# Cross attention: the row maxima of two steps turned, split and sent as one pair

## What was changed

The maxima of two steps, 2j and 2j+1, share one buffer of 32 columns; one turn makes 32 rows of them, one split takes 32 partitions, and two DMAs (32 rows of 128 bfloat16 each) write the guards of both steps. `load_guards` stands twice, on SyncE for the first pair and on ScalarE for all others. The turn and the split of pair j come in the odd step 2j-1, and its transfers are issued by ScalarE in that step after the first exponential and `take_u`; before, every step m had turn and split of m+2, and its transfers were issued after the second exponential.

```diff
-        row_max = m_.sb("row_max", [P, 2, HG, CH])
-        guard = m_.sb("guard", [HG * CH, 2, 2, P], BF16)
+        row_max = m_.sb("row_max", [P, 2, 2, HG, CH])
+        guard = m_.sb("guard", [2 * HG * CH, 2, 2, P], BF16)
...
-            def load_guard(m):
-                act.wait_ge(s["guard_done"], m + 1)
+            def load_guards(j):
+                act.wait_ge(s["guard_done"], j + 1)
+                n, g = divmod(2 * j, NG)
                 for k in range(2):
-                    nc.scalar.dma_start(q_aug[ROWS + k:ROWS + k + 1, m // NG % 2, m % NG].rearrange(
-                        "s h (c t) -> s (h c) t", t=P), guard[:, m % 2, k, :]).then_inc(guard_in[m % 2], 16)
+                    nc.scalar.dma_start(q_aug[ROWS + k:ROWS + k + 1, n % 2, g:g + 2].rearrange(
+                        "s g h t -> s (g h t)").rearrange("s (x t) -> s x t", t=P), guard[:, j % 2, k, :]
+                        ).then_inc(guard_in[j % 2], 16)
...
-            def turn(m):
-                pe.wait_ge(s["max_taken"], 4 * m + 4)
-                need(pe, s["guard_done"], m)
-                pe.transpose(turn_ps[0:HG * CH, 0:P], row_max[:, m % 2].rearrange("p h c -> p (h c)"),
+            def turn(j):
+                pe.wait_ge(s["max_taken"], 8 * j + 8)
+                need(pe, s["guard_done"], j)
+                pe.transpose(turn_ps[0:2 * HG * CH, 0:P], row_max[:, j % 2].rearrange("p g h c -> p (g h c)"),
                              ident[:, :]).then_inc(s["turned"], 1)
             def scores(m, x):
                 n, g = divmod(m, NG)
                 if x == 0:
-                    pe.wait_ge(guard_in[m % 2], 32 * (m // 2) + 32)
+                    pe.wait_ge(guard_in[m // 2 % 2], 32 * (m // 4) + 32)
...
-                            if step(m + 2):
-                                turn(m + 2)
+                            if m % 2 == 1 and step(m + 2):
+                                turn((m + 1) // 2)
...
-                        if x == 1 and step(m + 2):
-                            load_guard(m + 2)
+                        if x == 0 and m % 2 == 1 and step(m + 2):
+                            load_guards((m + 1) // 2)
...
-            def split(m):
-                dve.wait_ge(s["turned"], m + 1)
-                need(dve, guard_in[m % 2], 32 * (m // 2))
-                turned = turn_ps[0:HG * CH, 0:P]
-                nc.vector.tensor_copy(guard[:, m % 2, 0, :], turned).then_inc(s["guard_high"], 1)
+            def split(j):
+                dve.wait_ge(s["turned"], j + 1)
+                need(dve, guard_in[j % 2], 32 * (j // 2))
+                turned = turn_ps[0:2 * HG * CH, 0:P]
+                nc.vector.tensor_copy(guard[:, j % 2, 0, :], turned).then_inc(s["guard_high"], 1)
...
-                    if step(m + 2):
-                        split(m + 2)
+                    if m % 2 == 1 and step(m + 2):
+                        split((m + 1) // 2)
```

More of the change, by code:

```diff
@@ L910, in load_k @@
                     r0 += k * HD
-            def load_guard(m):
-                sp.wait_ge(s["guard_done"], m + 1)
+            def load_guards(j):
+                sp.wait_ge(s["guard_done"], j + 1)
+                n, g = divmod(2 * j, NG)
                 for k in range(2):
-                    sp.dma_start(q_aug[ROWS + k:ROWS + k + 1, m // NG % 2, m % NG].rearrange(
-                        "s h (c t) -> s (h c) t", t=P), guard[:, m % 2, k, :]).then_inc(guard_in[m % 2], 16)
+                    sp.dma_start(q_aug[ROWS + k:ROWS + k + 1, n % 2, g:g + 2].rearrange(
+                        "s g h t -> s (g h t)").rearrange("s (x t) -> s x t", t=P), guard[:, j % 2, k, :]
+                        ).then_inc(guard_in[j % 2], 16)
             def store_u(m):
@@ L1018, in _ @@
             store_parts(1)
-            load_guard(0)
             load_q(1, 0)
-            load_guard(1)
+            load_guards(0)
             load_q(1, 1)
@@ L1193, in project_last @@
                     pe.wait_ge(s["max_taken"], 4 * M)
-                    pe.wait_ge(s["guard_done"], M)
+                    pe.wait_ge(s["guard_done"], M // 2)
                 for k in range(NT):
@@ L1273, in _ @@
                     maxima(m, c)
-                if m >= 1:
-                    turn(m - 1)
+                if m == 1:
+                    turn(0)
             for c in range(KC):
@@ L1647, in maxima @@
                 dve.wait_ge(s["max_mm"], 4 * m + c + 1)
-                nc.vector.tensor_reduce(row_max[:, m % 2, :, c], mx_ps[:, c % 2, :, 0:CT], AX_X,
+                nc.vector.tensor_reduce(row_max[:, m // 2 % 2, m % 2, :, c], mx_ps[:, c % 2, :, 0:CT], AX_X,
                                         ALU.max).then_inc(s["max_taken"], 1)
-            def split(m):
-                dve.wait_ge(s["turned"], m + 1)
-                need(dve, guard_in[m % 2], 32 * (m // 2))
-                turned = turn_ps[0:HG * CH, 0:P]
-                nc.vector.tensor_copy(guard[:, m % 2, 0, :], turned).then_inc(s["guard_high"], 1)
-                dve.wait_ge(s["guard_high"], m + 1)
-                nc.vector.tensor_tensor(guard[:, m % 2, 1, :], turned, guard[:, m % 2, 0, :], ALU.subtract
+            def split(j):
[3 more added lines that the diff above has]
+                nc.vector.tensor_copy(guard[:, j % 2, 0, :], turned).then_inc(s["guard_high"], 1)
+                dve.wait_ge(s["guard_high"], j + 1)
+                nc.vector.tensor_tensor(guard[:, j % 2, 1, :], turned, guard[:, j % 2, 0, :], ALU.subtract
                                         ).then_inc(s["guard_done"], 1)
@@ L1699, in _ @@
                     third_part(1)
-                if m >= 1:
-                    split(m - 1)
+                if m == 1:
+                    split(0)
             for a in range(2):
```

## The computation

```python
def _L0_xattn_ref(x1, x2, Wq, bq, Wk, bk, Wv, bv, Wo, bo):   # DIM 256, 16 heads of 16
    q = x1 @ Wq.T + bq                                       # x1: 4 x 1024 x 256
    k = x2 @ Wk.T + bk                                       # x2: 4 x 77 x 256
    v = x2 @ Wv.T + bv
    ...                                                      # (split into heads)
    scale = 1.0 / jnp.sqrt(jnp.asarray(HEAD_DIM, dtype=q.dtype))
    scores = jnp.einsum('bhnd,bhmd->bhnm', q, k) * scale
    attn = jax.nn.softmax(scores, axis=-1)
    o = jnp.einsum('bhnm,bhmd->bhnd', attn, v)
    ...
    return o @ Wo.T + bo
...
x = _layernorm(x + _L0_xattn_ref(x, ctx_1024, ...), axis=-1)
```

## The kernel as it stood

| | before |
|---|---|
| time, median of 3 runs | 914.63 us (908.1 to 917.49) |
| profiled execution: its own time / span | 909.7 us / 907.6 us |
| TensorE matmul busy | 803.5 us (89%) |
| VectorE busy | 718.6 us (79%) |
| ScalarE busy | 575.2 us (63%) |
| GpSimd busy | 240.9 us (27%) |
| scores of the cross attention, L1167, TensorE | 41.0 us busy, 128 matmuls, 403 ns each |
| exponentials of the cross attention, L1382, ScalarE | 64.9 us busy, 64, 1014 ns each |
| row maxima, L1648, VectorE | 54.5 us busy, 128, 465 ns each |

### Profiler output for the unedited kernel

One profiled execution on the slowest core, in us unless ns is written; L12 is line 12 of the kernel. 1 busy time (PEld: TensorE's weight loads), 2 busy tenths in 40 slices (PEclk: granted clock), 3 DMA queues, 4 the chain that ended last, 5 costly groups with the idle time before them and its releaser, 6 DMA issues. The chain is left out here.

```text
span 907.6 us, 15876 instructions
## 1 busy us (share of the span) xinstructions
PE 803.5 (89%) x5384; PEld 363.3 (40%) x5384; DVE 718.6 (79%) x2018; ACT 575.2 (63%) x736; POOL 240.9 (27%) x285
## 2 busy tenths in 40 slices
PE   7958649999999999999999998889998988868695
PEld 4533213333333333333333342455454544443263
DVE  2869967899999999999999953565788675679797
ACT  2542236776766776676676668465687775549884
POOL 2000012122311222112311144422233321229066
PEclk9977758999999999999999999888899898979799
DMA  7566245221123221222221322787686664212023
GB/s 256 168 194 208 75 121 156 85 92 45 49 86 97 74 72 52 77 69 74 74 73 49 108 69 76 180 209 178 176 202 171 173 163 130 80 71 93 0 82 105
DMA packets 79514, 102.46 MB, mean 113 GB/s; under 512 B 26693, under 2 KB 57802, under 8 KB 76362
## 3 DMA queue, kind: packets, MB, share of 16 engines
q1 hardware_dynamic: 77514, 101.21, 38.0%
q10 hardware_dynamic: 1920, 0.25, 0.2%
HBM read 62.19 MB, written 34.54 MB: 107 GB/s over the span
## 5 line engine op out<-in xcount | busy, mean ns | idle before, releaser
L1329 ACT ACTIVATE tl_probs<-tl_scores_ps 128x1024 f32<-128x1024 f32 (+1 forms) x320 | 283.4, 939 | 148.0 <-PE tl_scores_ps L1085 147.8
L672 DVE CUSTOM_DVE_ANT_0 sa_unused<-sa_mx_ps,sa_mask 128x512 bf16<-128x512 f32 (+3 forms) x512 | 222.5, 485 | 26.8 <-PE sa_mx_ps L650 23.2
L650 PE MATMUL sa_mx_ps<-sa_k_aug,sa_q_aug 96*128 96x512 bf16 (+3 forms) x768 | 217.2, 343 | 23.8 <-DVE sa_part_max L672 11.9
L1085 PE MATMUL tl_scores_ps<-sa_q_aug,sa_k_aug 98*128 98x512 bf16 (+3 forms) x768 | 175.0, 330 | 9.8 <-SPq L855 6.2
L676 DVE TENSOR_REDUCE sa_part_max<-sa_mx_ps 128x1 f32<-128x512 f32 x256 | 164.3, 684 | 16.6 <-PE sa_mx_ps L650 15.8
L1539 POOL TENSOR_SCALAR_AFFINE_SELECT tl_probs<-tl_probs 128x512 f32<-128x512 f32 x128 | 79.6, 634 | 310.6 <-ACT tl_probs L1329 310.4
L1101 PE MATMUL tl_u_ps<-tl_probs,sa_v_aug 128*32 128x512 f32 (+3 forms) x1536 | 157.7, 498 | 1.0 <-POOL tl_probs L1539 0.7
L650 PEld LDWEIGHTS sa_mx_ps<-sa_k_aug,sa_q_aug 96*128 96x128 bf16 x768 | 66.6, 98 | 190.0 <-DVE sa_part_max L672 89.5
L1085 PEld LDWEIGHTS tl_scores_ps<-sa_q_aug,sa_k_aug 98*128 98x128 bf16 x768 | 67.6, 99 | 60.4 <-ACT tl_probs L1329 12.4
L1382 ACT ACTIVATE tl_probs<-tl_scores_ps 77x1024 f32<-77x1024 f32 x64 | 64.9, 1014 | 35.6 <-PE tl_scores_ps L1167 35.6
L1101 PEld LDWEIGHTS tl_u_ps<-tl_probs,sa_v_aug 128*32 128x32 f32 x1536 | 33.6, 108 | 65.6 <-issue 55.9
(11 more groups left out here) (171 smaller groups left out, 1038.8 us busy)
## 6 DMA issues: line engine op xcount, KB each, us to landing
u_self<-tl_u_sb SPq DMA_DIRECT2D x32, 256.0 KB, 2.2
q_parts<-pj_parts SPq DMA_DIRECT2D x8, 768.0 KB, 3.8
sa_q_aug<-q_parts SPq DMA_DIRECT2D x16, 384.0 KB
xq_parts<-tl_parts SPq DMA_DIRECT2D x8, 768.0 KB, 4.4
sa_q_aug<-xq_parts SPq DMA_DIRECT2D x16, 384.0 KB, 5.8
pj_xT<-in_xT SPq DMA_DIRECT2D x8, 512.0 KB, 5.1
sa_q_aug<-q_parts SPq DMA_DIRECT2D x16, 256.0 KB
residual<-in_x SPq DMA_DIRECT2D x8, 512.0 KB, 4.2
```

The lines of the kernel that those rows point to most:

```text
L650: mm = pe.matmul(self.mx_ps[:, at_bank % self.NMAX, at:at + w], self.q_aug[0:ROWS, g, h, c * P:(c + 1) * P], self.k_aug[0:ROWS, g, k0:k0 + ...
L672: last = nc.vector.tensor_tensor_reduce(self.unused[:, at_bank % self.NMAX, at:at + w], scores_in, self.mask[:, TH - w:TH], 1.0, -3.0e38, ...
L1085: mm = pe.matmul(scores_ps[:, x, y, at:at + w], k_self[0:ROWS + 2, g, kb * P:(kb + 1) * P], q_self[0:ROWS + 2, g, 2 * x + y, half * TH + q ...
L1329: nc.scalar.activation(probs[:, (g * NU + u) % NBUF, 2 * x:2 * x + 2, 0:w], scores_ps[:, x, :, 0:w], ACT.Exp, scale=QK_SCALE).then_inc(sel ...
```

## Expected

TensorE was taken to set the pace in the cross attention. 914.6 - 4.5 (turns) - 3 (guard waits saved) + 16 (new guard waits) = 923 us, taken as 920 because some waits overlap others; range 904 to 934.

## On the chip

Run time went up by 4.2%.

| | before | after |
|---|---|---|
| time, median | 916.06 us (908.1 to 918.43, 4 runs) | 953.7 us (947.36 to 959.21, 4 runs) |
| ratio after to before | | 1.0421 (95% interval 1.0376 to 1.0465) |
| profiled execution: time / span | 909.7 / 907.6 us | 947.36 / 945.3 us |
| TensorE matmul busy | 803.5 us | 819.8 us |
| TensorE idle, span less busy | 104.1 us | 125.5 us |

The kernel became 4.2% slower; the forecast was 920 us in a range of 904 to 934. Of the 37.7 us by which the profiled span grew, 21.4 are idle time of TensorE and 16.3 are matmuls that took longer, although 16 turns are gone.

What follows compares the result with a forecast made beforehand.

Steps and rivals of the forecast that it cites:

- 13 us more for guards: TensorE's waits for guards in the cross attention: 16 us added in first steps, perhaps 3 us saved in second steps.
- 4.5 us less matmul time: On TensorE's path in the cross attention, 16 turns of 0.28 us each go, 4.5 us.
- The side: Forecast 920 us against 914.6 before, slower; chances 0.37 slower by over 1%, 0.48 within 1%, 0.15 faster by over 1%.
- the first mechanism: The first step of each pair loses slack: its guard, formerly used in step m+2, is used at the head of m+1.
- The sum: Time before, less turns and saved guard waits, plus new waits: 914.6 - 4.5 - 3 + 16 = 923 us.
- the waits of first steps: TensorE waits for first-step guards: four short steps at 1.6 us and twelve long ones at 0.8 us, 16 us.
- just in time at the median of 2.9 us: In long odd steps the second transfer lands some 4.5 us after the turn; scores start 4.9 us after it.
- the issue of transfers had spare time: In the cross attention VectorE and the issue of transfers have spare time, so only what TensorE executes or waits for counts.
- The saving: Pairing removes 16 of 32 turns from TensorE's path, 0.28 us each, 4.5 us.
- the second step's guard: The guard of each pair's second step comes a step early, cutting perhaps 3 us from the 6.6 us of guard waits.

## Review

### Why the prediction was wrong

The main cause of the loss is the point in ScalarE's order at which the guards are sent, not the merging. With the kernel before changed in nothing but that point (the transfers of two steps issued together in the odd step, ahead of the second exponential; one turn, one split and two transfers for each step kept) the time was 947.8 us, 3.9% (3.5 to 4.3) above the kernel before; the full change took 953.7 us, 4.2% (3.8 to 4.7) above it. TensorE waits for guards that come late and for exponentials that are held up, and behind such waits its clock is lower.

In the profiled executions the span grew by 37.7 us. TensorE's waits for guards grew by 18.0 us (6.6 to 24.6), its waits for exponentials by 5.1 (5.0 to 10.1) and its matmul time by 16.3; its waits for row maxima fell by 1.8. The prediction had 13 us more for guards (16 lost, 3 saved), nothing for exponentials, and 4.5 us less matmul time. So the step that failed most is the matmul time, taken as unchanged but for the turns, which missed by 20.8 us; the other two terms missed by about 5 us each.

- **The side and the first mechanism were named, the size wasn't.** The forecast, 920 us, was that the first step of each pair loses slack and waits for its guard. All nine waits for guards in the changed kernel stand in first steps. With the second scores reading no guard in the changed kernel (the maxima's subtraction left out) the time fell from 953.7 to 922.8 us.
- **Missing: what a wait does to the matmuls after it.** The sum took matmuls at the durations of before. Behind a standstill of 6.9 us the granted clock was 0.50 (1.2 GHz) for 12.6 us, after 1.00 before it, and eight value matmuls took 1.94 us instead of 1.07. TensorE's busy time rose by 16.3 us with 16 turns fewer; with the guards not read it fell by 15.0, to 804.8 us. The Trainium skill tells of the same pattern in "TensorE: Matmul & The Clock Gate", section "HAM oscillation — how this bites in real kernels": waits for DMA let the clock fall, and the next work starts at half rate; the trace agrees, with 0.50 behind the wait of 6.9 us.
- **The waits for guards were put too low.** The prediction put 16 us on the waits of first steps, with long odd steps, those with a projection, at 0.8 us on average because a guard would land just in time at the median of 2.9 us. They came to 24.6 us. On the weight-load row 24.6 of 29.1 us stand behind guards sent in the fourth step of a half, in which SyncE has some 2 MB of loads and stores in flight. Five of these seven steps are long ones, 15.4 us; the longest wait, 6.8 us, is behind a short one, where the two transfers issued from 763.62 us on released TensorE only at 771.39. With the large loads held until these guards had landed, TensorE's waits for guards fell from 24.6 to 8.1 us and the time to 938.1 us. The median mixed guards sent into a quiet queue with guards sent into a busy one, and the change moved the ones needed first into the busy one: in the kernel before, one such guard was issued 0.4 us before SyncE's loads began, and after the change 2.9 us behind it. The page "DMA: Bandwidth & Descriptors" of the Trainium skill says in "Issuing engines are not separate DMA queues" that transfers issued by different engines run on the same 16 DMA engines and interleave; this case agrees, the guard issued at 763.62 us from ScalarE's queue landing late among SyncE's transfers.
- **Missing: ScalarE's order.** The prediction said that the issue of transfers had spare time. The issue was moved ahead of the second exponential, and on ScalarE's queue that exponential then stands behind the wait for the split and two issues of 0.6 us each: in the changed kernel without the guards read, one started at 751.57 us for scores that were done at 750.35. With no guard read, moving the issue back behind the exponential brought the time from 922.8 to 909.3 us.
- **The saving wasn't there.** The prediction booked 4.5 us for 16 turns. With no guard read and the issue put back, the paired kernel took 909.3 us (0.997 of the kernel before, 0.995 to 0.999) and the unpaired one with no guard read 905.6 (0.993, 0.989 to 0.996): no gain from pairing turns, splits and transfers shows.
- **About right, for another reason: the second step's guard.** The prediction took 3 us off because that guard would come a step early. It is turned in the same step as before and issued only about half a step earlier. The waits of second steps, 5.3 us in the kernel before, did go: both guards of a pair now travel in the same two transfers, and the first step has waited for them already.

Taken off one after the other, as ratios to the kernel before (the change 1.0421; with no guard read 1.0098; with the issue put back as well 0.9969; the unpaired kernel with no guard read 0.9928): waiting for the guards, 1.0421 - 1.0098 = 3.2%, of which the kernel before has 1 - 0.9928 = 0.7% too; the issue's place 1.0098 - 0.9969 = 1.3%; and a rest of 0.9969 - 0.9928 = 0.4%, by which the two kernels' intervals still overlap. The shares of the first two hold for this order of taking them off: the exponential's place was priced with no guard read, where TensorE waited 18.2 us for exponentials, against 10.1 with the guards read. The paired kernel with its guards read and the issue behind the second exponential wasn't tried.

### What to carry to other kernels

When small work is merged over steps, write down for each consumer when its input is sent now and when it is needed; the first member of a group loses the slack that the merging takes, and that can be worth more than the operations saved. Price the transfer by what else is in flight at its new place, not by its median over the kernel, and price a new wait of TensorE with the matmuls behind it at a lower clock: here 18.0 us more of waits for guards came with 16.3 us more of matmul time. On a queue that works in order, look at what stands behind a moved DMA issue and the semaphore it waits for: here one exponential per pair, 1.3% of the time when no guard was read.

### What the runs showed of the hardware

Two transfers of 8 KB, of a kind that landed in 1.8 us at best, kept TensorE waiting for 6.8 us when some 2 MB issued by another engine were in flight. Two issues on ScalarE's queue held up an exponential by 1.2 us. After a standstill of 6.9 us TensorE worked at 1.2 GHz for at least 12.6 us, though it was busy 11.9 of them.
